# Another order for spreading inverse roots, for the first pair of tiles and for the first loads, in a cross-attention, self-attention and expert kernel

## The chip, the core and the metric

The kernel runs on one core of a Trainium2 chip. A core has five engines with instruction streams of their own: PE (TensorE, matrix products into the eight banks of PSUM), DVE (VectorE), ACT (ScalarE), POOL (GpSimd) and SP (SyncE, which here only starts transfers). They wait for each other by semaphores. The metric is the time of one execution in microseconds (us), as the median of several runs.

## The reference

`x` holds 32 sequences of 32 tokens with 512 channels; `ctx_768` holds 257 context rows of 384 channels for each sequence. Three layers follow each other, each with a residual:

```python
x = x + xattn(_layernorm(x), ctx_768, ...)     # cross-attention, one head
x = x + attn(_layernorm(x), ...)               # self-attention, 16 heads, rotary
x = x + ffn(_layernorm(x), ...)                # 8 experts, 2 per token

def xattn(modality1, modality2, ...):
    x1 = layernorm(modality1, ln1_g, ln1_b)
    x2 = layernorm(modality2, ln2_g, ln2_b)
    q = x1 @ Wq + bq
    k = x2 @ Wk + bk
    v = x2 @ Wv + bv
    scores = einsum('bqe,bke->bqk', q, k) * E ** (-0.5)
    ctx = einsum('bqk,bke->bqe', softmax(scores), v)
    return ctx @ Wo + bo
```

The change lies in the cross-attention and in the loads ahead of it.

## The kernel before

The 1024 tokens are eight tiles of 128 tokens (four sequences of 32 tokens each), worked on in four pairs of tiles. The program is written out by hand, one block for each engine; what stands in a block runs in that order, and each engine waits where the block says so. Nothing else sets the order.

The cross-attention never makes keys or values. It joins the weights first: `Wq` with `Wk` (folded with the norm's gain on DVE by `fold(e)`, lines L1078 to L1082, and multiplied on PE in L372, four row blocks `e`), and `Wv` with `Wo` (`join_values`, three products of four matmuls each, L422, into banks 6, 7 and 0; L427 is the same for the bias, into bank 1). Float32 products run as two records each in the trace.

For each pair of tiles PE then runs, in this order:

- `queries_T` (L365): the normalised tokens turned, into banks 0 and 1. Only for the first pair this stands between the products of the joined weights.
- `asked` (L443, float16 parts) and `asked_bias` (L458): queries times joined weights.
- `roots_spread` (L397, L399): the inverse standard deviation of each context row, computed on POOL (`inverse_root`, L1593) from DVE's statistics (`ctx_stats`, L1068 and L1071), is spread over the 32 tokens of its sequence. For each tile, sequence `b` has its own group of 32 columns of PE's array (`tile_position=(0, b * L)`) and its own 32 rows of bank `t`. Two products of 128 columns fill 256 keys; a product of one column fills the last key, by 32 of the 128 rows of the array.
- `sums_T` (L354) of the pair before, `context_scores` (L471), `context_result` of the pair before (L508, L511), `probs_T` (L354), `queries_T` of the next pair, and `context_sums` (L487, L492).

ACT copies the spread roots out of PSUM (`roots_out`, L793), scales the queries of a later pair (`queries_scaled`, L758 into `xn`) and cuts high parts of the joined values (L831). DVE takes the maximum of the scaled scores (`context_max`, L1131 to L1135), makes the weights of the left key and the reciprocal sums (`context_left_probs`, L1143 and L1145), cuts the low parts of the joined values (L1251), adds the bias rows (L1257 to L1261) and scales the turned weights (`probs_scaled`, L1154 and L1158). `query_stats` (L1037) is the statistics of a pair of token tiles; `query_second` and `query_shift` (L1103 to L1118) turn them into the factors that `queries_scaled` needs, with POOL's answer between them.

In the first pair PE also waits, before it turns the second pair's queries, until DVE has cut the last joined values (semaphore `m2_lo`) and has read the bias out of bank 1 (`bvo`), since both lie in banks that the queries overwrite:

```python
                if pair == 0:
                    pe.wait_ge(s["m2_lo"], CC)
                    pe.wait_ge(s["bvo"], 1)
```

Of the kernel before, what the change touches and what calls it, by code (L numbers as in the profile page):

```python
# [40 lines left out]
PASSES = ((0, 0), (0, 1), (1, 0))  # L41
W_PIECES = 4
PIECE = EXPERT // W_PIECES
ROW_SLOTS = 2
# [40 lines left out]
def program(nc, t_in, out):  # L85

    with ExitStack() as ctx:
# [81 lines left out]
        x1 = c.take(KC * 2 * P).bitcast(F16).rearrange("p (a k t) -> p a k t", a=2, k=KC)  # L169
        cv = c.take(2, DC)  # L170
        x2a = c.take(CC * 2 * P).bitcast(F16).rearrange("p (a k t) -> p a k t", a=2, k=CC)
        ctx_n = ctx_region[:, :].rearrange("p (s b c d) -> p s b c d", s=4, b=BT, c=2)
# [99 lines left out]
        def _(sp):  # L272
# [23 lines left out]

            sp.dma_start(x_tiles[:, 0:2], x_dram[:, 0:2]).then_inc(s["x_in0"], 16)
            sp.dma_start(ln2_rows, t_in["ln2_rows"]).then_inc(s["ln2_in"], 16)
            for e in range(KC):
                part = slice(e * P, (e + 1) * P)  # L300
                sp.dma_start(wkT[:, e, :], t_in["wkT"][part, :]).then_inc(qk_in[e], 16)
                sp.dma_start(wqT[:, e, :], t_in["wqT"][part, :]).then_inc(qk_in[e], 16)
            sp.dma_start(cols[:, :], t_in["cols"]).then_inc(s["cols_in"], 16)
            sp.dma_start(consts[:, :], t_in["consts"]).then_inc(s["const_in"], 16)
# [43 lines left out]
        def _(pe):  # L348
# [10 lines left out]
            def queries_T(pair):  # L359

                for t in range(2):
# [4 lines left out]
                    last.then_inc(s["x1T_ps"], 1)  # L366

            for e in range(KC):
                pe.wait_ge(qk_in[e], 32)
                pe.wait_ge(s["folded"], e + 1)  # L370
                for d in range(KC):
                    mm = nc.tensor.matmul(bank[2 + d][:, 0:DC + 1], wqT[:, e, d * P:(d + 1) * P], wkT[:, e, 0:DC + 1],  # L372
                                          start=(e == 0), stop=(e == KC - 1))
                    if e == KC - 1:
                        mm.then_inc(s["m1_ps"], 1)
                if e == 1:
                    pe.wait_ge(s["const_in"], 16)
                    queries_T(0)
# [7 lines left out]
            def roots_spread(pair):  # L386
# [5 lines left out]
                for t in range(2):  # L392
                    tile = 2 * pair + t
                    for b in range(BT):
                        rows_of, at = slice(b * L, (b + 1) * L), dict(start=True, stop=True, tile_position=(0, b * L), skip_group_check=True)
                        for c2 in range(2):
                            nc.tensor.matmul(bank[t][rows_of, c2 * P:(c2 + 1) * P],  # L397
                                             cx_rstd[:, tile % 4, 2 * b + c2:2 * b + c2 + 1].to_broadcast([P, L]), ident, **at)
                        mm = nc.tensor.matmul(bank[t][rows_of, KEYS - 1:KEYS],  # L399
                                              ident[0:B, tile * BT + b:tile * BT + b + 1].to_broadcast([B, L]), l_rstd[0:B, :], **at)  # L400
                    mm.then_inc(s["r_ps"], 1)
# [10 lines left out]
            def join_values():  # L412

                pe.wait_ge(s["vo_weights_in"], 32)
                for k in range(CC):
                    if k == 1:
                        pe.wait_ge(s["q_bias"], 1)
                        roots_spread(0)
                    if k == 2:
                        pe.wait_ge(s["r_out"], 2)  # L420
                    for e in range(KC):
                        mm = nc.tensor.matmul(bank[(6, 7, 0)[k]][:, :], wvT[:, e, k * P:(k + 1) * P], wo[:, e, :],  # L422
                                              start=(e == 0), stop=(e == KC - 1))
                    mm.then_inc(s["m2_ps"], 1)
                pe.wait_ge(s["bv_step"], KC + 1)
                for e in range(KC):
                    mm = nc.tensor.matmul(bank[1][:, :], bv_total[:, e:e + 1].to_broadcast([P, P]), wo[:, e, :],  # L427
# [316 lines left out]
        @block.scalar  # L744
        def _(act):
            act.wait_ge(s["cols_in"], 16)

# [70 lines left out]
            asked_bias_out()  # L818
            queries_scaled(1)
            roots_out(0)  # L820
            for pair in range(PAIRS):
# [4 lines left out]
                if pair + 1 == PAIRS:  # L826
                    cut_self_high(0)
                if pair == 0:
                    for k in range(CC):
                        act.wait_ge(s["m2_ps"], k + 1)  # L830
# [193 lines left out]
        def _(dve):  # L1024
# [23 lines left out]
            def x_at(tile):  # L1048
                return x[:, tile * D:(tile + 1) * D]

            count(nc.vector.memset(neg_half, -0.5), "route", wait=False)
            dve.wait_ge(s["x_in0"], 16)

# [40 lines left out]
            def query_stats(pair):  # L1094
                if pair:
                    dve.wait_ge((s["x_in1"], s["x_in"])[pair > 1], 16)
                norm_stats([x_at(2 * pair), x_at(2 * pair + 1)], stats, mv, ve, s["ln1_ve"])
# [22 lines left out]
            def queries_low(pair):  # L1120
                dve.wait_ge(s["x1_hi"], pair + 1)
                nc.vector.tensor_tensor(x1[:, 1], x1T, x1[:, 0], ALU.subtract).then_inc(s["x1_lo"], 1)

            def context_max(pair):
# [77 lines left out]

            query_stats(0)
            dve.wait_ge(s["ln2_in"], 16)
            fold(0)
            query_second(0)
            fold(1)
            first_query_scale()
            fold(2)
            fold(3)  # L1210
# [22 lines left out]
            nc.vector.tensor_tensor(bias16[:, 1, :], bias_of[:, 0:KC], bias16[:, 0, :], ALU.subtract).then_inc(s["left_bias"], 1)  # L1233
            ctx_stats(0)
            dve.wait_ge(s["bias_const_ps"], 1)
            nc.vector.tensor_copy(bias_of[:, KC:KC + 1], bank[5][:, 256:257]).then_inc(s["left_bias"], 1)
            ctx_stats(1)
            left_stats()
            query_stats(1)
            value_bias()  # L1240
            query_second(1)
            query_shift(1)
            for pair in range(PAIRS):
# [4 lines left out]
                if pair == 0:  # L1248
                    for k in range(CC):
                        dve.wait_ge(s["m2_hi"], k + 1)  # L1250
                        nc.vector.scalar_tensor_tensor(m2[:, 1, k, :], bank[(6, 7, 0)[k]][:, :], ln2_g_scaled[:, k:k + 1], m2[:, 0, k, :],  # L1251
                                                       ALU.mult, ALU.subtract).then_inc(s["m2_lo"], 1)
                    ctx_stats(2)
                    dve.wait_ge(s["rows_in"], 32)
# [6 lines left out]
                    nc.vector.scalar_tensor_tensor(bo16[32:64, :], row("bo")[32:64, :], W_SCALE, bo16[32:64, :],  # L1261
                                                   ALU.mult, ALU.subtract).then_inc(s["bvo"], 1)
                if pair:
                    context_residual(pair - 1, (0,))
                if pair + 2 < PAIRS:
                    query_stats(pair + 2)
# [505 lines left out]
```

## Time and profile before

| | us |
|---|---|
| median of three runs | 591.13 |
| lowest and highest | 587.52, 591.81 |
| profiled execution | 589.23 |
| its span, first to last instruction | 587.0 |
| PE busy in the span | 505.8 (86%) |
| DVE busy in the span | 382.0 (65%) |
| ACT, POOL busy | 252.2 (43%), 111.0 (19%) |

The span is 2.2 us shorter than the profiled execution's time. An engine's busy time is the time in which the trace shows an instruction of it; the chain that ended last is followed back from the last instruction to whatever released each one. The granted clock of PE is given as a share of 2.4 GHz: 1.00 is that, 0.50 is 1.2 GHz. The cross-attention takes the span from about 9 to 162 us; self-attention and the experts, which the change does not touch, take the rest.

### The profile page before, as it was taken

The page shows a single profiled execution, that of the slowest core. Times are in us where ns is not written, and L with a number is a line of the kernel's source. Part 1 is how long each engine was busy: PE and PEld are TensorE (multiplying, and loading weights), DVE is VectorE, ACT ScalarE, POOL GpSimd, SP SyncE. Part 2 cuts the span into 40 slices and gives each one's busy share as a digit, 9 for nine tenths or more (in the row PEclk, how much of TensorE's full clock was granted, in tenths as well). Part 3 has the DMA queues.
Part 4 walks back from the last instruction along what each step waited for, and adds up shares of the span by engine and source line. Part 5 has one row for each costly group of instructions (what it writes and reads, how often), then busy time and mean ns, then how long its engine had stood idle before and what let it go on. Part 6 is the DMA issues. An engine that isn't in the chain of part 4 may idle for free.

```text
span 587.0 us, 11022 instructions
## 1 busy us (share of the span) xinstructions
PE 505.8 (86%) x3598; PEld 288.7 (49%) x3599; DVE 382.0 (65%) x850; ACT 252.2 (43%) x391; POOL 111.0 (19%) x88
## 2 busy tenths in 40 slices
PE   3979699999889899986730799999999999999993
PEld 2745275564558486845430344445445444544441
DVE  5575848655897989888886566756562736673330
ACT  0403245354437848574620255454443525552120
POOL 1030311110505040400472001211211121121112
PEclk9999699999999999988755789999999999999997
DMA  8995148960003999153288158987585875745222
GB/s 321 401 392 232 55 167 321 366 242 1 0 1 136 380 380 342 38 167 121 86 289 304 44 180 225 286 260 218 113 259 126 220 216 154 251 72 90 54 54 37
DMA packets 56128, 111.56 MB, mean 190 GB/s; under 512 B 25216, under 2 KB 26272, under 8 KB 50976
## 3 DMA queue, kind: packets, MB, share of 16 engines
q1 hardware_dynamic: 25152, 87.64, 41.4%
q10 hardware_dynamic: 26640, 13.73, 9.6%
q0 software_dynamic: 4304, 9.77, 7.7%
q8 instruction: 20, 0.33, 0.2%
q14 instruction: 12, 0.10, 0.0%
HBM read 76.19 MB, written 29.43 MB: 180 GB/s over the span
## 4 chain that ended last, share of the span: by engine, by line
PE 72%; DVE 16%; issue 4%; DMA 3%; ACT 2%; POOL 2%; SPq 0%; ACTq 0%; POOLq 0%; DVEq 0%
PE bank L707 20%; PE bank L725 19%; PE bank L527 5%; PE bank L354 4%; PE bank L397 3%; PE bank L443 3%; PE bank L511 3%; PE bank L492 2%; PE bank L372 2%; PE bank L471 2%; PE bank L487 1%; DVE ctx_region L1309 1%; PE bank L604 1%; PE bank L422 1%; DMA routed_rows<-shared,ints 1%
## 5 line engine op out<-in xcount | busy, mean ns | idle before, releaser
L707 PE MATMUL bank<-wbuf,ctx_region 128*128 x504 | 116.7, 390 | 6.4 <-issue 5.4
L1443 DVE SCALAR_TENSOR_TENSOR wbuf<-ctx_region,wbuf 128x2048 f32 (+1 forms) x28 | 62.9, 2288 | 32.7 <-ACT wbuf L889 32.7
L1688 POOL DMA_INDIRECT out<-misc,ints x21 | 38.6, 1839 | 229.6 <-ACT misc L970 174.9
L707 PEld LDWEIGHTS bank<-wbuf,ctx_region 128*128 128x128 f16 x504 | 49.0, 100 | 66.3 <-issue 14.2
L889 ACT ACTIVATE wbuf<-ctx_region 128x2048 f32 (+1 forms) x28 | 51.9, 1902 | 29.4 <-issue 29.4
L1593 POOL TENSOR_TENSOR small<-small 128x2 f32<-128x2 f32 (+2 forms) x25 | 27.1, 1087 | 186.1 <-DVE small L1043 181.3
L725 PE MATMUL bank<-wbuf,actT 128*128 x264 | 58.8, 379 | 1.0 <-DVE actT L1553 1.0
L989 ACT ACTIVATE ctxT_region<-bank 128x512 f32<-128x512 f32 x42 | 25.1, 597 | 67.8 <-PE bank L707 67.8
L725 PE MATMUL bank<-wbuf,xn 128*128 x240 | 53.4, 379 | 0.0
L527 PE MATMUL bank<-ctx_region,wbuf 128*128 128x256 f16 x384 | 43.3, 273 | 3.7 <-DVE ctx_region L1195 3.7
L1547 DVE CAST ctxT_region<-ctxT_region 128x1024 f16<-128x1024 f32 x21 | 14.6, 694 | 42.9 <-ACT ctxT_region L989 42.9
L527 PEld LDWEIGHTS bank<-ctx_region,wbuf 128*128 128x128 f16 x384 | 37.2, 98 | 9.6 <-DVE ctx_region L1195 4.5
L725 PEld LDWEIGHTS bank<-wbuf,actT 128*128 128x128 f16 x264 | 25.8, 98 | 32.1 <-issue 1.2
L725 PEld LDWEIGHTS bank<-wbuf,xn 128*128 128x128 f16 x240 | 23.4, 98 | 28.4
L1549 DVE TENSOR_TENSOR ctxT_region<-ctxT_region 128x1024 f16<-128x1024 f32 x21 | 25.7, 1225 | 0.7
L354 PE MATMUL bank<-ident,ctxT_region 128*128 128x128 f16 x336 | 22.4, 219 | 2.1 <-DVE ctxT_region L1547 1.4
L354 PEld LDWEIGHTS bank<-ident,ctxT_region 128*128 128x128 f16 x336 | 20.4, 98 | 7.4 <-DVE ctxT_region L1547 1.9
L397 PE MATMUL bank<-consts,small 128*32 128x128 f32 x128 | 21.2, 291 | 3.0 <-POOL small L1593 3.0
L553 PE MATMUL bank<-wbuf,ctx_region 128*128 128x512 f16 x96 | 21.4, 379 | 0.0
L372 PE MATMUL bank<-wbuf 128*128 128x385 f32 x32 | 12.9, 566 | 9.5 <-DVE wbuf L1082 9.5
L994 ACT COPY actT<-bank 128x1024 f16<-128x1024 f16 x11 | 11.0, 1001 | 21.6 <-PE bank L354 21.6
L910 ACT COPY ctxT_region<-misc 32x512 f32<-32x512 f32 x32 | 19.7, 615 | 1.1 <-DVE misc L1354 0.8
(219 smaller groups left out, 809.3 us busy)
## 6 DMA issues: line engine op xcount, KB each, us to landing
ctx_region<-in_experts SPq DMA_DIRECT2D x28, 1024.0 KB, 5.3
routed_rows<-ctxT_region SPq DMA_DIRECT2D x1, 16900.0 KB, 50.7
ctxT_region<-in_ctxT SPq DMA_DIRECT2D x8, 1542.0 KB, 11.2
ctx_region<-in_ctx SPq DMA_DIRECT2D x8, 1536.0 KB, 9.1
ctx_region<-routed_rows ACTq DMA_DIRECT2D x23, 260.0 KB, 4.1
wbuf<-in_experts SPq DMA_DIRECT2D x4, 1024.0 KB, 4.8
out<-x ACTq DMA_DIRECT2D x8, 256.0 KB, 2.4
x<-in_x SPq DMA_DIRECT2D x2, 512.0 KB, 8.8
```

Of the source, the lines that this page charges most:

```text
L354: last = nc.tensor.transpose(dst[0:piece.shape[1], at:at + n], piece, identity[0:n, 0:n])
L372: mm = nc.tensor.matmul(bank[2 + d][:, 0:DC + 1], wqT[:, e, d * P:(d + 1) * P], wkT[:, e, 0:DC + 1], start=(e == 0), stop=(e == KC - 1))
L397: nc.tensor.matmul(bank[t][rows_of, c2 * P:(c2 + 1) * P], cx_rstd[:, tile % 4, 2 * b + c2:2 * b + c2 + 1].to_broadcast([P, L]), ident, **at)
L527: mm = nc.tensor.matmul(bank[first + e // 2][:, e % 2 * 256:e % 2 * 256 + 256], w[w_part][:, k, e * P:(e + 1) * P], xnT[:, x_part, k, :], ...
L707: mm = nc.tensor.matmul(bank[half][:, :], xgT[:, b, x_part, k * P:(k + 1) * P], w16[:, ds(at + (w_part + k * EH + half * 512), 512)], star ...
L725: mm = nc.tensor.matmul(bank[5 + b][:, :], hT[b][:, h_part, k * P:(k + 1) * P], w16[:, ds(at + (w_part + W2_AT + k * D), D)], start=(k == ...
L889: nc.scalar.activation(w16[:, ds(at + (HIGH + n * PIECE), PIECE)], src_[:, n * PIECE:(n + 1) * PIECE], ACT.Copy, scale=W_SCALE).then_inc(s ...
L989: nc.scalar.activation(h[:, half * 512:half * 512 + 512], bank[half][:, :], ACT.Silu, scale=1.0 / W_SCALE).then_inc(s["h"], 1)
L1443: nc.vector.scalar_tensor_tensor(w16[:, ds(at + (LOW + n * PIECE), PIECE)], src_[:, piece], W_SCALE, w16[:, ds(at + (HIGH + n * PIECE), PI ...
L1549: tt(h16[:, 1, :], h, h16[:, 0, :], ALU.subtract).then_inc(s["h_lo"], 1)
L1593: nc.gpsimd.tensor_tensor(out_, in_, neg_half[0:parts, 0:n], ALU.pow).then_inc(s[f"{name}_rstd"], 1)
L1688: nc.gpsimd.indirect_dma_start(out, bass.IndirectOffsetOnAxis(idx[:, slot_no:slot_no + 1].bitcast(U32), axis=0), y_out[:, slot_no, :], Non ...
```

## The change

Six edits, all in the cross-attention's part of the program:

1. `roots_spread` runs, for a tile, first the eight products of 128 columns with the column group changing at each product, then the four products of one column.
2. In `join_values` the first pair's spreading stands ahead of the third joined product and no longer ahead of the second; the bias product (now `join_biases`) stands between the spreading and the third joined product.
3. On DVE, in the first pair: the second pair's root arithmetic goes behind the maximum and the left weights; the low parts of the joined values, the third tile's statistics and the next tokens' statistics are put in another order. On ACT the second pair's queries are scaled behind the first pair's exponentials.
4. SP starts the first two tiles of `x` behind the first row blocks of the weights; DVE folds the first block before it takes the tokens' statistics.
5. Twelve products of zeros stand ahead of PE's first weights, written into bank 6, with the zeros set by DVE at its start.
6. ACT runs one exponential of two columns ahead of its first wait, so its function table is loaded there.

```diff
@@ PE @@
+            pe.wait_ge(s["route"], 1)
+            for n in range(SPARE):
+                nc.tensor.matmul(bank[6][:, :], zeros16[:, 0:P], zeros16, start=True, stop=True)
             for e in range(KC):
                 pe.wait_ge(qk_in[e], 32)
...
                 for t in range(2):
                     tile = 2 * pair + t
+                    for c2 in range(2):
+                        for b in range(BT):
+                            i = 2 * b + c2
+                            nc.tensor.matmul(bank[t][b * L:(b + 1) * L, c2 * P:(c2 + 1) * P],
+                                             cx_rstd[:, tile % 4, i:i + 1].to_broadcast([P, L]), ident,
+                                             start=True, stop=True, tile_position=(0, b * L), skip_group_check=True)
                     for b in range(BT):
-                        rows_of, at = slice(b * L, (b + 1) * L), dict(start=True, stop=True, tile_position=(0, b * L), skip_group_check=True)
-                        for c2 in range(2):
-                            nc.tensor.matmul(bank[t][rows_of, c2 * P:(c2 + 1) * P],
-                                             cx_rstd[:, tile % 4, 2 * b + c2:2 * b + c2 + 1].to_broadcast([P, L]), ident, **at)
-                        mm = nc.tensor.matmul(bank[t][rows_of, KEYS - 1:KEYS],
-                                              ident[0:B, tile * BT + b:tile * BT + b + 1].to_broadcast([B, L]), l_rstd[0:B, :], **at)
+                        i = tile * BT + b
+                        mm = nc.tensor.matmul(bank[t][b * L:(b + 1) * L, KEYS - 1:KEYS],
+                                              ident[0:B, i:i + 1].to_broadcast([B, L]), l_rstd[0:B, :],
+                                              start=True, stop=True, tile_position=(0, b * L), skip_group_check=True)
                     mm.then_inc(s["r_ps"], 1)
...
                     if k == 1:
                         pe.wait_ge(s["q_bias"], 1)
+                    if k == 2:
                         roots_spread(0)
-                    if k == 2:
-                        pe.wait_ge(s["r_out"], 2)
+                        join_biases()
...
+            def join_biases():
+
                 pe.wait_ge(s["bv_step"], KC + 1)
+                pe.wait_ge(s["r_out"], 2)
@@ SP @@
-            sp.dma_start(x_tiles[:, 0:2], x_dram[:, 0:2]).then_inc(s["x_in0"], 16)
             sp.dma_start(ln2_rows, t_in["ln2_rows"]).then_inc(s["ln2_in"], 16)
...
                 sp.dma_start(wqT[:, e, :], t_in["wqT"][part, :]).then_inc(qk_in[e], 16)
+                if e == 0:
+                    sp.dma_start(x_tiles[:, 0:2], x_dram[:, 0:2]).then_inc(s["x_in0"], 16)
@@ ACT @@
+            act.wait_ge(s["route"], 1)
+            nc.scalar.activation(q_bias, neg_half[:, 0:2], ACT.Exp)
             act.wait_ge(s["cols_in"], 16)
...
             asked_bias_out()
-            queries_scaled(1)
             roots_out(0)
...
                 if pair == 0:
+                    queries_scaled(1)
                     for k in range(CC):
                         act.wait_ge(s["m2_ps"], k + 1)
@@ DVE @@
+            nc.vector.memset(zeros16, 0.0)
             count(nc.vector.memset(neg_half, -0.5), "route", wait=False)
-            dve.wait_ge(s["x_in0"], 16)
...
-            query_stats(0)
             dve.wait_ge(s["ln2_in"], 16)
             fold(0)
+            query_stats(0)
+            fold(1)
             query_second(0)
-            fold(1)
+            fold(2)
             first_query_scale()
-            fold(2)
             fold(3)
...
             ctx_stats(0)
+            ctx_stats(1)
+            left_stats()
             dve.wait_ge(s["bias_const_ps"], 1)
             nc.vector.tensor_copy(bias_of[:, KC:KC + 1], bank[5][:, 256:257]).then_inc(s["left_bias"], 1)
-            ctx_stats(1)
-            left_stats()
+            value_bias()
             query_stats(1)
-            value_bias()
-            query_second(1)
-            query_shift(1)
...
                 context_max(pair)
                 context_left_probs(pair)
                 if pair == 0:
-                    for k in range(CC):
-                        dve.wait_ge(s["m2_hi"], k + 1)
-                        nc.vector.scalar_tensor_tensor(m2[:, 1, k, :], bank[(6, 7, 0)[k]][:, :], ln2_g_scaled[:, k:k + 1], m2[:, 0, k, :],
-                                                       ALU.mult, ALU.subtract).then_inc(s["m2_lo"], 1)
-                    ctx_stats(2)
+                    query_second(1)
+                    query_shift(1)
+                    ctx_stats(2, (0,))
+                    values_low(0)
                     dve.wait_ge(s["rows_in"], 32)
                     dve.wait_ge(s["bvo_ps"], 1)
...
+                    values_low(1)
+                    ctx_stats(2, (1,))
+                    query_stats(2)
+                    values_low(2)
```

`values_low(k)` is the cut that stood in the removed loop, for one `k`.

On PE, from the joined values to the transposed weights of the first pair, the program had this order (the products L397 and L399 stand there eight times in turn, of which two are shown):

```order
L422 MATMUL bank<-wbuf 128x512 x4
L397 MATMUL bank<-consts,small 32x128 x2
L399 MATMUL bank<-small,consts 32x1
L397 MATMUL bank<-consts,small 32x128 x2
L399 MATMUL bank<-small,consts 32x1
L422 MATMUL bank<-wbuf 128x512 x8
L427 MATMUL bank<-wbuf,small 128x512 x4
```

In the changed kernel, at the same place:

```order
L432 MATMUL bank<-wbuf 128x512 x8
L403 MATMUL bank<-consts,small 32x128 x8
L408 MATMUL bank<-small,consts 32x1 x4
L403 MATMUL bank<-consts,small 32x128 x8
L408 MATMUL bank<-small,consts 32x1 x4
L441 MATMUL bank<-wbuf,small 128x512 x4
L432 MATMUL bank<-wbuf 128x512 x4
```

The spreading (L397 and L399, now L403 and L408) has moved behind the second joined product, and the bias product (L427, now L441) ahead of the third. In a tile the 128-column products stand together, and so do the one-column products.

On DVE, in the first pair, behind the left weights (L1143, L1145, in the changed kernel L1163, L1165), the order before was:

```order
L1145 RECIPROCAL small<-small 128x1
L1251 SCALAR_TENSOR_TENSOR wbuf<-bank,small,wbuf 128x512 x3
L1068 BN_STATS small<-ctx_region 128x6 x4
L1071 BN_STATS small<-ctx_region 128x6 x4
L1042 BN_AGGR small<-small 128x2 x8
L1043 TENSOR_SCALAR small<-small 128x8
L1257 TENSOR_TENSOR rows<-bank,rows 64x512
L1259 TENSOR_SCALAR bo<-rows 64x512
L1261 SCALAR_TENSOR_TENSOR bo<-rows,bo 32x512
L1037 BN_STATS small<-x 128x6 x2
```

And in the changed kernel (root arithmetic L1124 and L1133, low parts L1141, bias rows L1274 to L1278):

```order
L1124 TENSOR_TENSOR small<-small 128x2
L1133 SCALAR_TENSOR_TENSOR small<-small 128x2
L1084 BN_STATS small<-ctx_region 128x6 x4
L1141 SCALAR_TENSOR_TENSOR wbuf<-bank,small,wbuf 128x512
L1274 TENSOR_TENSOR rows<-bank,rows 64x512
L1276 TENSOR_SCALAR bo<-rows 64x512
L1278 SCALAR_TENSOR_TENSOR bo<-rows,bo 32x512
L1141 SCALAR_TENSOR_TENSOR wbuf<-bank,small,wbuf 128x512
L1087 BN_STATS small<-ctx_region 128x6 x4
L1058 BN_AGGR small<-small 128x2 x8
L1059 TENSOR_SCALAR small<-small 128x8
L1053 BN_STATS small<-x 128x6 x2
```

Behind the last row come the end of the tokens' statistics and the third low part (L1141), then the scaling of the turned weights. The root arithmetic has moved in from ahead of the maximum, and the last low part has moved to the end of this stretch.

## Rows read from the trace of the kernel before

**Rows 1.** The page: the chain that ended last, its share by line.

```profile
PE bank L707 20%; PE bank L725 19%; PE bank L527 5%; PE bank L354 4%; PE bank L397 3%; PE bank L443 3%; PE bank L511 3%; PE bank L492 2%; PE bank L372 2%; PE bank L471 2%; PE bank L487 1%; DVE ctx_region L1309 1%; PE bank L604 1%; PE bank L422 1%; DMA routed_rows<-shared,ints 1%
```

**Rows 2.** The chain in order of time: start us, us, what.

```profile
47.60 7.08 PE bank L422 x16
...
64.97 1.64 PE bank L487 x2
...
79.08 0.55 PE bank L397 x4
...
84.68 0.80 PE bank L354 x6
...
88.54 2.05 PE bank L511 x9
...
103.62 0.55 PE bank L397 x4
```

**Rows 3.** Timeline of PE: start, us, line, tiles, forms, count [idle before].

```profile
33.89 3.68 PE L422 MATMUL bank<-wbuf 128*128 128x512 f32 x8
40.55 0.60 PE L397 MATMUL bank<-consts,small 128*32 128x128 f32 x4 [2.98 <-POOL small L1593]
...
61.43 1.75 PE L365 MATMUL bank<-consts,xn 128*128 128x128 f32 x8 [2.68 <-issue]
...
73.55 4.95 PE L443 MATMUL bank<-shared,wbuf 128*128 128x256 f16 x36
...
85.41 2.81 PE L471 MATMUL bank<-ctxT_region,misc 128*32 128x257 f32 x48
...
95.25 1.50 PE L492 MATMUL bank<-ctx_region,misc 128*32 128x384 f32 x16
...
98.94 4.10 PE L443 MATMUL bank<-shared,wbuf 128*128 128x256 f16 x36
```

**Rows 4.** Timeline of DVE, same columns, first and second pair.

```profile
7.56 0.56 DVE L1078 SCALAR_TENSOR_TENSOR wbuf<-wbuf,actT 128x385 f32<-128x385 f32 x1 [1.77 <-DMA wbuf<-in_wqT]
...
42.72 0.16 DVE L1103 TENSOR_TENSOR small<-small 128x2 f32<-128x2 f32 x1
...
46.34 0.43 DVE L1131 TENSOR_TENSOR misc<-bank,misc 128x257 f32<-128x257 f32 x1 [1.90 <-ACT misc L793]
...
48.04 0.43 DVE L1131 TENSOR_TENSOR misc<-bank,misc 128x257 f32<-128x257 f32 x1 [0.37 <-ACT misc L793]
...
50.19 0.16 DVE L1145 RECIPROCAL small<-small 128x1 f32<-128x1 f32 x1
...
55.42 0.75 DVE L1251 SCALAR_TENSOR_TENSOR wbuf<-bank,small,wbuf 128x512 f16<-128x512 f32 x1 [2.68 <-ACT wbuf L831]
56.09 1.93 DVE L1068 BATCH_NORM_STATS2 small<-ctx_region 128x6 f32<-128x384 f32 x4
...
60.65 0.68 DVE L1257 TENSOR_TENSOR rows<-bank,rows 64x512 f32<-64x512 f32 x1
...
62.53 1.29 DVE L1037 BATCH_NORM_STATS2 small<-x 128x6 f32<-128x512 f32 x2
...
64.24 0.42 DVE L1154 TENSOR_TENSOR misc<-bank,small 128x256 f32<-128x256 f32 x1
...
108.68 0.17 DVE L1043 TENSOR_SCALAR small<-small 128x8 f32<-128x8 f32 x1
```

**Rows 5.** Timeline of ACT, same columns, first pair.

```profile
44.48 1.52 ACT L758 ACTIVATE xn<-x,small 128x512 f32<-128x512 f32 x2 [10.09 <-DVE small L1118]
45.91 0.35 ACT L793 COPY misc<-bank 128x257 f32<-128x257 f32 x1
```

**Rows 6.** The issue of wo by SP; its size and us to landing.

```profile
10.99 9.17 SPq L277 DMA_DIRECT2D wbuf<-in_wo  x1
...
wbuf<-in_wo SPq DMA_DIRECT2D x1, 1024.0 KB, 22.3
```

**Rows 7.** Stretch: us, busy (instructions) by engine, PE's clock, DMA, GB/s.

```profile
61.70:75.30 13.60, 11.81 (x53) 4.51 (x52) 10.05 (x34) 5.43 (x13) 3.75 (x4) 0.50 0.32 115
```

More of the change, by code:

```diff
@@ L42 @@
 W_PIECES = 4
+SPARE = 12
 PIECE = EXPERT // W_PIECES
@@ L170, in program @@
         cv = c.take(2, DC)
+        zeros16 = cv.rearrange("p t d -> p (t d)").bitcast(F16)[:, 0:512]
         x2a = c.take(CC * 2 * P).bitcast(F16).rearrange("p (a k t) -> p a k t", a=2, k=CC)
@@ L1094, in query_stats @@
             def query_stats(pair):
-                if pair:
-                    dve.wait_ge((s["x_in1"], s["x_in"])[pair > 1], 16)
+                dve.wait_ge((s["x_in0"], s["x_in1"], s["x_in"])[min(pair, 2)], 16)
                 norm_stats([x_at(2 * pair), x_at(2 * pair + 1)], stats, mv, ve, s["ln1_ve"])
@@ L1122, in queries_low, with values_low @@
                 nc.vector.tensor_tensor(x1[:, 1], x1T, x1[:, 0], ALU.subtract).then_inc(s["x1_lo"], 1)
+            def values_low(k):
+                dve.wait_ge(s["m2_hi"], k + 1)
+                nc.vector.scalar_tensor_tensor(m2[:, 1, k, :], bank[(6, 7, 0)[k]][:, :], ln2_g_scaled[:, k:k + 1], m2[:, 0, k, :],
+                                               ALU.mult, ALU.subtract).then_inc(s["m2_lo"], 1)
             def context_max(pair):
@@ L1262, in _ @@
                                                    ALU.mult, ALU.subtract).then_inc(s["bvo"], 1)
+                    values_low(1)
+                    ctx_stats(2, (1,))
+                    query_stats(2)
+                    values_low(2)
                 if pair:
                     context_residual(pair - 1, (0,))
-                if pair + 2 < PAIRS:
+                if pair and pair + 2 < PAIRS:
                     query_stats(pair + 2)
```

## The prediction

> **What bounds the kernel now.** I read the page first: of the chain that ended last, the products that spread the inverse roots (L397) are 3% by themselves [rows 1]. Then the chain in order of time for the first 120 us, for the places where PE's sequence hangs on another engine [rows 2]. It hangs once for long: PE spreads the first pair's roots at 40.55, runs L422 from 47.60, and L487 starts only at 64.97. The PE timeline shows the idle stretch, 2.68 us ahead of L365 at 61.43, and that what follows is slow: L443 takes 4.95 us at 73.55 and 4.10 at 98.94 [rows 3]. The DVE timeline shows who holds PE up: from 46.34, when ACT has delivered the first spread roots, DVE works through its own queue (maximum, low halves of the joined values, statistics, bias) until 64.9 [rows 4]. So the first pair is bound by DVE's queue, which starts when the first roots come out. In the next pairs PE has hardly a gap; a shorter PE step there is time gained until DVE's queue is late.
>
> **Part 1: the start.** DVE's first fold waited 1.77 us for a transfer [rows 4] that now has the 512 KB of x behind it instead of ahead. PE's first weights come 1 to 2 us earlier. The twelve products of zeros fill PE before that: nine of 512 columns take 2.05 us at full clock [rows 2], so twelve at half clock take some 5.5 and are done near 7, before the first fold is at 8. ScalarE's table load moves ahead of its first wait. I cost all of this at a gain of 0.5 us. What hides the rest is the load of wo, issued at 10.99 and landed 22.3 us later, at 33.3 [rows 6]: L422 needs it. PE came there at 33.89 without idling [rows 3]; now it comes near 32 and waits. Moving x changes nothing in the bytes ahead of wo. Ends: 0 and 0.6; without that cover it would be up to 2.
>
> **Part 2: where the first roots stand.** Two L422 products now go ahead of them: 33.4 + 7.1 (sixteen records [rows 2]) = 40.5, against 40.55 before, when POOL's root came last after 2.98 us of idle [rows 3]. The roots start when they did; PE's idle time is filled with work that came later.
>
> **Part 3: the spreading.** Before, each column group did two 128-column products (four records, 0.55 us) and a one-column product, 0.70 us a group, 5.60 a pair at full clock (79.08 to 84.68) [rows 2]. Now neighbours lie in different groups. The trace has that pattern twice: L492, 384 columns, 16 records in 1.50 us, 94 ns each; L471, 257 columns, 48 in 2.81, 59 ns each [rows 3]. That is 0.23 to 0.24 ns a column, so 128 columns should cost 30 ns: 16 x 0.030 = 0.48 us a tile. The one-column products are 8 records, between 25 ns (an estimate: a third) and 75 ns (two take 0.15 now): I take 0.3 us. Another 0.11 us a tile is left for the change of shape. That makes 0.9 us a tile, 1.8 a pair, a saving of 3.8. Ends: L471's 59 ns and the slow one-column price give 3.3 a pair (2.3 saved); a quarter of a lone record and the quick price give 1.3 (4.3 saved). I take 3.8, as L492 has the same loop over groups.
>
> The Trainium skill (TensorE: Matmul & The Clock Gate, Part 3: Packing small matmuls) gives three products in different column groups 2.38 times the speed of the same in turn. By that ratio, 0.79 a group, a record costs some 34 ns and the sum below is 0.5 us smaller.
>
> **Part 4: DVE's queue in the first pair.** First roots out at 40.5 + 0.9 + 0.35 for ACT's copy [rows 5] = 41.7, not 46.3. Then by DVE's new order, with [rows 4]: maximum and left weights of both tiles, 46.34 to 50.35 less the 0.37 waited, 3.6: 45.3. The second pair's root arithmetic, moved here from ahead of it, with POOL's answer, 42.72 to 44.48 [rows 4, 5], 1.8: 47.1. Half of the third tile's statistics, 1.9: 49.0. ACT needs 1.5 for xn [rows 5] and some 0.7 for the first cut, so DVE waits to 49.3. Low half 0.7, bias rows 1.9, low half 0.7, other half of the statistics 2.7, statistics of x 1.7, last low half 0.7: 57.7. Only then may PE turn the next queries (L365), since that cut frees bank 0. PE is idle from 50.3 (roots to 42.3, copy, L427 and the third product at 3.5 each, transposes 0.8), so I take L365 at half clock as at 61.43, 1.8 us: L487 starts at 59.5; DVE's scaled weights (0.7) are there at 58.4. Against 64.97: **5.5 us earlier**. Ends: 4.2 (one more us waited on ACT) and 6.5 (L365 at full clock, so that 58.4 decides).
>
> **Part 5: the clock.** It was at half from 61.7 to 75.3 [rows 7], after an idle time of 2.6 us, and came back 1.8 us into L443. The idle time is now 7 us, so half clock again; when it ends is open. Ends: as before (0), or not within L443 (twice 4.1 instead of 4.95, 3.3 lost). I take 0.9, nearer the row.
>
> **Part 6: later pairs.** Three more spreadings, 3 x 3.8 = 11.4. Late next is DVE: in the second pair it ends the seventh tile's statistics at 108.85 [rows 4], 5.2 us after the roots began (103.62 [rows 2]). With the shorter roots the sums could be cut 2.8 us after that beginning; DVE comes 2.4 later, and after the transposes PE has only L471 (2.8 [rows 3]) to cover this and the cut's 1.0: one us lost. In the first pair those statistics end before the roots, in the third there are none. ACT's copies and the transfers stay ahead.
>
> **Sum.** -5.5 + 0.9 - 11.4 + 1.0 = -15.0 (part 1 lies inside the 5.5). The profiled execution took 589.23 (span 587.0), 1.9 below the median of 591.13: 574.2 on its own basis, 576.1 on the median's. I say **575**. Ends of the sum: about -19 with everything good, -7 with slow spreading and late clock: 568 to 584.
>
> **Rivals.**
> *The spreading does not overlap* (the change does not do what it says). Each record keeps 0.138 us; only changes of shape go, 0.4 us a pair. The second tile's roots then come out at 46 and hold DVE 2.9 us longer: -2.6 + 0.9 - 1.2 = -2.9, 587 to 588. For it: L397 records stand 0.138 us apart now. Against it: L471 and L492. Chance 0.05. The Trainium skill (same page and part, on what overlaps) states that a weight load overlaps running products only where the row group differs, and here every product uses all rows. By that rule this rival holds; the 59 and 94 ns a record of the trace speak against the rule.
>
> *The wait for wo costs the clock.* PE idles 1.3 us before L422. If the clock falls there as at 61.7, L422 loses about 1.7 us and all behind it moves: 577. For it: the gap of 2.68 us had half clock behind it; against it: this one is half as long. Chance 0.2.
>
> *DVE is late in every pair.* 2 us lost in each of three instead of 1 in one: 580. For it: DVE's waits there are short; against it: only the second pair has seventh-tile statistics to do. Chance 0.1.
>
> *Slower: half clock stays.* PE's idle time from 50.3 to 57.7 leaves the clock at half and L443 does not bring it back, as 61.7 to 75.3 was half with PE busy 11.81 of 13.6 us [rows 7]. Each us of half clock costs half a us, so it is slower than before from 30 us more of it, past about 102. With all of the next pair at half (some 21 us more, and the 3.3 of part 5): 599. Against it: 1.8 us of L443 sufficed before. Chance 0.03.
>
> **Numbers.** Forecast 0.62; rivals 0.05, 0.2, 0.1, 0.03. The range leaves out the first and the last and some tails. A measurement of this kernel tells about 1%, 5.9 us, from no change: faster means below 585.2. Forecast, wo and DVE lie below it but for tails: 0.90 faster, 0.07 the same, 0.03 slower.
>
> **What would show it.** In the changed kernel's profile: the spreading about 1 us a tile, with records some 30 ns apart; DVE's first maximum near 41.8; PE idle before the joined values (their start near 33.4) and about 7 us before the second pair's queries are turned; the first context sums near 59.5; under 2 us from the last bias product to the transposes of the sums. Wrong would be records 0.1 us apart, half clock beyond 80, or DVE's first maximum after 44.

## The result, and the profile after

| | before | changed |
|---|---|---|
| median of ten runs, us | 591.0 | 573.1 |
| lowest and highest | 587.52, 593.78 | 570.38, 574.23 |
| ratio of the two, 95% interval | | 0.9701 (0.9674 to 0.9728) |
| profiled execution, us | 589.23 | 574.96 |
| its span | 587.0 | 573.2 |

The changed kernel is 3.0% faster, against a forecast of 575 and a range of 568 to 584. The medians stand 17.9 us apart and the two profiled executions 14.3, since the one of before lies 1.8 below its median and the one of after 1.9 above. The traces are compared with each other, so they have 14 us to explain. In all that follows a median is of all runs of a kernel, and a ratio leaves out the runs over 1.5% above its fastest: two of the kernel before (592.98 and 593.21) and one of 1310.0 us in the kernel with all rows.

Timeline of PE, changed kernel (start, us, line, tiles, forms, count, [idle before <-releaser]):

```profile
1.19 4.45 PE L373 MATMUL bank<-shared 128*128 128x512 f16 x12 [1.19 <-DVE small L1068]
7.94 4.52 PE L378 MATMUL bank<-wbuf 128*128 128x385 f32 x8 [2.30 <-DVE wbuf L1098]
...
24.09 5.76 PE L457 MATMUL bank<-shared,wbuf 128*128 128x256 f16 x36
30.41 2.81 PE L485 MATMUL bank<-ctxT_region,misc 128*32 128x257 f32 x48 [0.56 <-ACT misc L774]
...
35.37 8.80 PE L432 MATMUL bank<-wbuf 128*128 128x512 f32 x16 [1.24 <-DMA wbuf<-in_wo]
44.11 0.65 PE L403 MATMUL bank<-consts,small 128*32 128x128 f32 x16
44.68 0.24 PE L408 MATMUL bank<-small,consts 32*32 32x1 f32 x8
...
61.16 1.97 PE L368 MATMUL bank<-consts,xn 128*128 128x128 f32 x8 [7.16 <-DVE wbuf L1141]
63.06 1.64 PE L501 MATMUL bank<-misc 32*128 32x384 f32 x2
...
71.65 4.70 PE L457 MATMUL bank<-shared,wbuf 128*128 128x256 f16 x36
...
76.86 0.64 PE L403 MATMUL bank<-consts,small 128*32 128x128 f32 x16
...
78.34 0.88 PE L357 MATMUL bank<-consts,shared 128*128 128x128 f32 x6
...
103.57 0.39 PE L522 MATMUL bank<-bo,two_rows 64*128 64x512 f16 x1 [1.19 <-DVE shared L1192]
...
138.66 5.41 PE L541 MATMUL bank<-ctx_region,wbuf 128*128 128x256 f16 x48 [1.25 <-DVE ctx_region L1215]
```

The last line is the first product of self-attention; in the kernel before it is this one:

```profile
151.91 5.41 PE L527 MATMUL bank<-ctx_region,wbuf 128*128 128x256 f16 x48 [1.25 <-DVE ctx_region L1195]
```

Timeline of DVE, the first maximum and the first scaled weights of the first pair:

```profile
45.45 0.43 DVE L1151 TENSOR_TENSOR misc<-bank,misc 128x257 f32<-128x257 f32 x1 [5.69 <-ACT misc L809]
...
61.02 0.42 DVE L1174 TENSOR_TENSOR misc<-bank,small 128x256 f32<-128x256 f32 x1
```

Stretches of the changed kernel (us, then busy by engine in the order PE, PE's weight loads, DVE, ACT, POOL; then PE's granted clock, DMA share, GB/s):

```profile
7.90:11.40 3.50, 3.46 (x6) 1.96 (x7) 2.25 (x8) 0.00 (x0) 0.42 (x1) 0.52 1.05 389
25.20:28.50 3.30, 3.30 (x18) 2.35 (x16) 3.30 (x8) 0.00 (x0) 0.00 (x0) 0.50 1.05 364
35.40:38.70 3.30, 3.30 (x4) 1.48 (x5) 3.20 (x15) 0.26 (x1) 1.92 (x2) 0.50 1.03 392
59.30:72.90 13.60, 11.74 (x50) 4.64 (x51) 9.36 (x33) 4.93 (x12) 4.19 (x4) 0.50 0.30 103
```

Where the 14 us are, place by place. A pair's spreading took 5.60 from its first record to the transposes behind it (79.08 to 84.68 [rows 2]); now it takes 1.48 (76.86 to 78.34). Three later pairs give 3 x 4.12 = 12.4, and 1.19 goes back where the second pair's first result waits for DVE. The first pair gives only 1.9: L501 starts at 63.06, where L487 started at 64.97 [rows 2]. From its first roots to L501 are 18.95 us where 24.42 were, 5.5 less, but the roots start at 44.11 where they started at 40.55 [rows 3], because the load of `wo` came late and the joined values then ran at half clock. The stretch at half clock behind it is there as before [rows 7].

### The profile page after: what moved, and what is told of

It reads as the page before. It is cut to its first block, busy times and chain, and to the rows that moved or that the text cites. A ratio compares the mean times of both kernels' runs of the same rounds, so it can differ in the third digit from the quotient of the medians.

```text
span 573.2 us, 11048 instructions
## 1 busy us (share of the span) xinstructions
PE 494.8 (86%) x3610; PEld 279.3 (49%) x3611; DVE 381.9 (67%) x851; ACT 253.0 (44%) x392; POOL 110.9 (19%) x88
## 4 chain that ended last, share of the span: by engine, by line
PE 67%; DVE 15%; DMA 6%; issue 4%; ACT 3%; POOL 2%; SPq 2%; ACTq 0%; POOLq 0%; DVEq 0%
PE bank L721 20%; PE bank L739 19%; PE bank L541 6%; PE bank L357 4%; DMA wbuf<-in_wo 4%; PE bank L525 3%; PE bank L506 2%; PE bank L567 2%; PE bank L432 2%; PE bank L457 2%; DMA routed_rows<-shared,ints 1%; PE bank L618 1%; DVE ctx_region L1330 1%; PE bank L501 1%; DVE small L1087 1%
## 5 line engine op out<-in xcount | busy, mean ns | idle before, releaser
L721 PEld LDWEIGHTS bank<-wbuf,ctx_region 128*128 128x128 f16 x504 | 48.9, 100 | 65.7 <-issue 13.3
L1005 ACT ACTIVATE ctxT_region<-bank 128x512 f32<-128x512 f32 x42 | 25.1, 597 | 67.2 <-PE bank L721 67.1
L774 ACT ACTIVATE shared<-bank,cols 128x256 f32<-128x256 f32 x16 | 7.7, 562 | 31.0 <-PE bank L368 31.0
L618 PE MATMUL bank<-wbuf,actT 128*128 128x512 f16 x64 | 16.8, 411 | 2.8 <-DVE small L1400 2.8
```

Of the source, the lines that this page charges most:

```text
L618: nc.tensor.matmul(bank[4 + t][:, :], ao[:, 0, t, k, :], swo16[:, w_part, k, :], start=(k == 0 and w_part == 0), stop=False)
L721: mm = nc.tensor.matmul(bank[half][:, :], xgT[:, b, x_part, k * P:(k + 1) * P], w16[:, ds(at + (w_part + k * EH + half * 512), 512)], star ...
L1005: nc.scalar.activation(h[:, half * 512:half * 512 + 512], bank[half][:, :], ACT.Silu, scale=1.0 / W_SCALE).then_inc(s["h"], 1)
```

## The experiments

### Which edit gives the gain

Three kernels share the runs of the kernel before on one chip. The first is the kernel before with edit 1 alone, the loops of `roots_spread`.

```diff
-for b in range(BT):
-    for c2 in range(2): ...            # 128 columns
-    ...                                # one column
+for c2 in range(2):
+    for b in range(BT): ...            # 128 columns
+for b in range(BT): ...                # one column
```

> The kernel before with the new order of the spreading alone (edit 1); the first pair's order and the start stay as before. Theory: the spreading carries nearly the whole gain, also in the first pair, because there DVE's queue starts when the first spread roots come out. Three later pairs 3 x 4.1 = 12.4 less 1.2 for DVE in the second; in the first pair the roots still start near 40.5, but DVE's first maximum comes at about 41.8 instead of 46.3 and the third joined product 5.5 earlier: the first context sums start near 59 instead of 64.97. About 574 (-17). Rival (the new order of the first pair is what frees it): only the later pairs' 11.2 come, about 580, first sums not before 63.

Measured: 572.33, ratio 0.9685 (0.9650 to 0.9720). The second is the changed kernel with the old loops put back (the diff in reverse).

> The changed kernel with the old order inside the spreading alone. Theory: the later pairs lose 12.4 and get DVE's 1.2 back, the first pair loses some 3.4 as the second tile's roots come out that much later: about 588. Rival (first pair's order carries the rest): 581 to 583, the first sums as early as in the changed kernel (63).

Measured: 587.73, ratio 0.9948 (0.9912 to 0.9983). The third is the changed kernel without edits 4 to 6.

```diff
-for n in range(SPARE): nc.tensor.matmul(bank[6][:, :], zeros16[:, 0:P], zeros16, ...)
-nc.scalar.activation(q_bias, neg_half[:, 0:2], ACT.Exp)
+sp.dma_start(x_tiles[:, 0:2], ...)     # first of all again, with query_stats(0) ahead of fold(0)
```

> The changed kernel without the start's edits: x first, DVE's statistics of x ahead of the first fold, no products of zeros, no early exponential. Theory: the start is covered by wo's landing, so nothing is lost; wo lands at 33.3 again and not 35.3 if it was the new order of transfers that delayed it, and the time is 571 to 573. Rival (the start carries part of the gain): 575 or more. Rival (wo's landing only differs from run to run): 573 with wo between 33 and 36.

Measured: 571.75, ratio 0.9682 (0.9646 to 0.9717). So edit 1 gives the gain by itself. The other five together give 0.5% where edit 1 is left out, and beside it nothing that these runs can tell (0.9685 without them, 0.9701 with them); the start gives nothing. In the third kernel's trace the roots start at 40.62, as the prediction had it, and the sums where it had them, at 59.57:

```profile
40.62 0.64 PE L399 MATMUL bank<-consts,small 128*32 128x128 f32 x16
...
59.57 1.64 PE L497 MATMUL bank<-misc 32*128 32x384 f32 x2
```

Timeline of PE in the first kernel, edit 1 alone:

```profile
40.12 0.64 PE L397 MATMUL bank<-consts,small 128*32 128x128 f32 x16 [2.98 <-POOL small L1597]
...
60.60 1.64 PE L491 MATMUL bank<-misc 32*128 32x384 f32 x2 [2.42 <-DVE misc L1162]
...
77.31 0.39 PE L512 MATMUL bank<-bo,two_rows 64*128 64x512 f16 x1 [0.48 <-DVE shared L1176]
```

Edit 1 alone brings the first sums 4.4 us forward, from 64.97 [rows 2] to 60.60. The new order of the first pair then shortens the way from the first roots to the sums from 20.48 us to 18.95, but PE idles 7.16 us on it, and the half clock behind that lasts 13.6 us where edit 1 alone has 6.8 (57.8 to 64.6). From the first roots to the first context result it is 37.77 us with the new order and 37.19 without it. That the clock takes back what the order gives is argued from these stretches; edit 1 alone with that idle time filled was not run.

### Why the spreading became short

The prediction's reason was that neighbours now lie in different column groups. The first kernel here goes back to group after group, but leaves the one-column products behind all eight others. It stands on the kernel with the start undone and PE's idle time filled, which is described below, as does the next.

```diff
-for c2 in range(2):
-    for b in range(BT): ...            # 128 columns
+for b in range(BT):
+    for c2 in range(2): ...            # 128 columns
 for b in range(BT): ...                # one column
```

> The kernel with the start undone and the fill, with only the two inner loops of the spreading exchanged: both products of a column group follow each other, then the next group; the one-column products stay behind all eight. Theory (it is the turn through the column groups that lets records run side by side, four at a time, while records of one group follow each other at 0.109 us): the 16 records of a tile take about 1.4 us instead of 0.57, a tile some 1.6 to 1.8 instead of 0.74, the pair 3.3 to 3.5 instead of 1.5; four pairs lose up to 8 us, less where DVE is waited for anyway (1.2 and 1.7 us in two pairs): 573. Rival (the gain comes from doing away with the changes between 128-row and 32-row products): 0.74 a tile and 567.7.

Measured: 568.74, ratio 0.9629 (0.9590 to 0.9669); the same kernel with the groups in turn took 568.68 on the same chip. Timeline of PE, second pair:

```profile
68.75 0.66 PE L398 MATMUL bank<-consts,small 128*32 128x128 f32 x16
69.35 0.24 PE L403 MATMUL bank<-small,consts 32*32 32x1 f32 x8
69.52 0.66 PE L398 MATMUL bank<-consts,small 128*32 128x128 f32 x16
...
70.28 0.87 PE L355 MATMUL bank<-consts,shared 128*128 128x128 f32 x6
```

1.53 us a pair against 1.48: the theory fell, as the program's order among the groups does not matter. In this trace four records start within 0.04 us (68.755 to 68.795) and the next four 0.13 us after the first four, much as in the changed kernel. Records of one group alone start 0.11 to 0.13 us apart in the kernel before, which points to different column groups running side by side in either order; the trace does not name a record's group. What is left is the one-column product between the others, which uses 32 rows of the array (`32*32`) where they use 128 (`128*32`). The next kernel has the old order, with that product over all 128 rows.

```diff
 for b in range(BT):
     for c2 in range(2): ...            # 128 columns
-    nc.tensor.matmul(..., ident[0:B, i:i + 1].to_broadcast([B, L]), l_rstd[0:B, :], **at)
+    nc.tensor.matmul(..., ident[:, i:i + 1].to_broadcast([P, L]), ident[:, i:i + 1], **at)
```

> The kernel with the start undone and the fill, with the spreading in the old inner order again (for each column group its two products of 128 columns and then its product of one column), but the one-column product now uses all 128 rows of the array, with a column of the identity on both sides, instead of 32 rows; so the last key's root is 1 here and is not the reference's. Theory (a change between products of 128 rows and of 32 rows lets PE run empty, eight times a tile in the old order; nothing else in that order costs): the records of the groups run side by side as in the other orders, 0.8 to 1.0 us a tile and 1.6 to 2.0 a pair, time 569. Rival (three products in a row in one column group, or a one-column product between the others, are what cost, whatever rows they use): 2.8 us a tile and 5.6 a pair as in the kernel before, so 4 us more in each pair less what DVE makes PE wait, 581.

Measured: 569.99, ratio 0.9655 (0.9588 to 0.9722); without the run of 1310.0 the median of the other three is 569.10. Timeline of PE, second pair:

```profile
68.54 0.65 PE L398 MATMUL bank<-consts,small 128*32 128x128 f32 x6
69.00 0.20 PE L401 MATMUL bank<-consts 128*32 128x1 f32 x2
69.03 0.41 PE L398 MATMUL bank<-consts,small 128*32 128x128 f32 x4
69.25 0.20 PE L401 MATMUL bank<-consts 128*32 128x1 f32 x2
69.28 0.41 PE L398 MATMUL bank<-consts,small 128*32 128x128 f32 x4
...
70.86 0.87 PE L355 MATMUL bank<-consts,shared 128*128 128x128 f32 x6
```

2.32 us a pair: nearer the theory (1.6 to 2.0) than the rival (5.6). This spreading differs from that of the kernel before in the rows and the operands of the one-column product alone. So in the old order the step from 128 rows to 32 and back, sixteen times a pair, costs 5.60 - 2.32 = 3.28 us, 0.2 each on average; the remaining 0.8 goes with the one-column products' place between the others, as the groups start 0.25 us apart there. The Trainium skill (TensorEngine Tiling (Array Packing), Tiling Modes, Key Properties) states that changing the tiling mode, not just the tile, drains TensorE. The runs agree in that each change costs 0.2 us; that TensorE runs empty at it they do not show directly.

### The load of wo

The changed kernel waited for `wo` in its trace. It ran again beside two variants: `x` loaded first (with the statistics first), and six products of zeros ahead of the wait.

```diff
+sp.dma_start(x_tiles[:, 0:2], ...)     # ahead of ln2_rows again; not behind the first weights
```

```diff
+for n in range(6): nc.tensor.matmul(bank[6][:, :], zeros16[:, 0:P], zeros16, ...)
 pe.wait_ge(s["vo_weights_in"], 32)
```

> The changed kernel itself once more, for a second trace of it beside the next three. In its first trace the load of wo landed at 35.3 us, PE waited 1.2 us for it and the joined values ran 8.8 us with the clock at half from 35.4 to 38.8. If moving x behind the first weights is what delays wo (theory), wo lands at 35 again, and the time is 573. If that was the one run (rival), wo lands at 33 to 34 here as it did before the change, the joined values take 7.1 us, and the median is still 573.

> The changed kernel with x loaded first again, and the tokens' statistics taken ahead of the first fold, as in the kernel before; the zeros and the early table load stay. Theory (x behind the first weights pushes wo back, and the idle time there takes the clock to half): wo lands at 33.0, the joined values begin without a drop of the clock, time 571.7, about what undoing all of the start gave. Rival (the landing of wo varies by itself): wo lands anywhere from 33 to 35.5 and the time is 573, as the changed kernel's.

> The changed kernel with six products of zeros (512 columns, into a bank that the joined values overwrite) ahead of PE's wait for wo. Theory (the wait itself costs nothing that matters, the drop of the clock behind it costs some 1.7 us): clock full through the joined values, these 7.1 us, time 571.4. Rival (what the joined values lose is covered by DVE's queue or lost elsewhere): 573, no difference to the changed kernel.

Measured: 572.45, 572.19 and 573.30, ratios 0.9717 (0.9675 to 0.9759), 0.9722 (0.9682 to 0.9762) and 0.9738 (0.9697 to 0.9779): not to be told apart. In the traces `wo` landed at 35.07, 32.78 and 32.85. Over all traces of this case it landed between 32.58 and 33.38 in the nine with `x` first, and at 32.85, 33.15, 34.38, 35.07 and 35.33 in the five with `x` behind the first weights. So the order can delay it by 2 us and does not always. Most of the delay lies ahead of the transfer: SP issued it at 10.29 to 10.99 in the nine and at 11.02 to 12.55 in the five, and from issue to landing it took 21.5 to 22.9 us in all. What makes SP late stays open. The third kernel did not meet the wait that it was to cover, so what the drop of the clock there costs was not measured alone. Nor does a wait for `wo` always bring the drop: PE waited 1.24 and 2.95 us in the changed kernel's two traces and the clock fell; it waited 1.16 us with the old loops and 1.45 with the idle time filled (below), and the joined values took 7.13 us at full clock.

### The clock, and DVE's queue

28 products of zeros behind the transposed weights of the first pair fill PE's idle time of 7.2 us, first in the changed kernel, then with the start undone, twice.

```diff
 probs_T(pair)
 if pair == 0:
+    for n in range(28): nc.tensor.matmul(bank[2][:, :], zeros16[:, 0:P], zeros16, ...)
     pe.wait_ge(s["m2_lo"], CC)
```

> The changed kernel with 28 more products of zeros (512 columns, into bank 2) behind the first pair's turned weights, where PE idled from 54.0 to 61.2. Theory: the half clock from 59 to 73 follows from that idle time; with PE busy it stays at 2.4 GHz, the queries, sums and joined queries of that pair lose 1.0 + 4.1 + 0.6 = 5.7, of which DVE takes back about 1.1 at the fifth tile's statistics: about 568.5. Rival (the clock falls anyway): 573 and half clock from about 60. Rival (DVE bounds that pair in any case): full clock, but 572.

> The changed kernel with edits 4 to 6 undone (x first, statistics first, no zeros ahead of the first weights, no early table load; 571.75 in an earlier job) and with 28 products of zeros in PE's idle time behind the transposed weights of the first pair. Theory (the start is worth nothing, the fill keeps the clock full where it was half from 54.5 to 64.8): the first context sums begin at 58.7 instead of 59.6, the second pair's first products follow at full clock, and DVE is late instead at the first context result by about 1 us: 570.2, the same as the changed kernel with the fill alone (570.18). Rival (the start is worth something once the clock is kept up): 571.5, over 1 us above that.

> The kernel with the start undone and 28 products of zeros once more, for the comparison on one chip with the next two. It took 567.68 in the job before, 0.9651 of the kernel before the change. Theory (the clock stays full from the first products to the end of the cross-attention whenever the fill is there): 567.7, ratio 0.965, no half clock before 150 us in this trace either. Rival (that run was lucky with the clock): 570 or more.

Measured: 570.18, 567.68 and 568.68, ratios 0.9640 (0.9596 to 0.9684), 0.9651 (0.9610 to 0.9692) and 0.9644 (0.9607 to 0.9682). On the chip of the second, the changed kernel took 572.45. Stretch and PE timeline of the second:

```profile
12.40:155.00 142.60, 132.95 (x1187) 78.96 (x1186) 112.56 (x326) 62.49 (x132) 26.13 (x19) 1.00 0.60 230
```

```profile
39.69 0.64 PE L398 MATMUL bank<-consts,small 128*32 128x128 f32 x16
...
57.78 0.91 PE L496 MATMUL bank<-misc 32*128 32x384 f32 x2
...
73.21 0.39 PE L517 MATMUL bank<-bo,two_rows 64*128 64x512 f16 x1 [1.20 <-DVE shared L1187]
```

The clock is full from 12.4 to 155. From the first roots to the first context result are 33.52 us here and 37.77 in the changed kernel (44.11 to 81.88): 4.25 less, although PE now waits 1.20 for DVE at its end; with the fill alone it is 33.52 too. So the half clock after the first pair, which the kernel before had too [rows 7], was worth some 4 us, and DVE is next. The last kernel takes the last low part out of DVE's way:

```diff
 values_low(1)
-ctx_stats(2, (1,)); query_stats(2); values_low(2); probs_scaled(0)
-ctx_stats(3, (0,)); queries_low(1); ctx_stats(3, (1,))
+values_low(2); probs_scaled(0); ctx_stats(2, (1,)); queries_low(1); query_stats(2); ctx_stats(3)
```

> The kernel of the run before this one, with the last low part of the joined values cut directly behind the second on DVE, the turned weights scaled next, and the second half of the third tile's statistics and the next tokens' statistics behind these; 15 products of zeros instead of 28, as the idle time is shorter. Theory (over the first two pairs DVE has no idle time to give, so the wait only moves): the second pair's queries are turned at 52.4 instead of 56.8 and the first sums begin at 53.4 instead of 57.8, 4.4 earlier; but the fourth tile's statistics now end near 63.9, PE waits some 2 us for its roots, and the cut of the first sums comes near 72.2, so the first context result begins 1.0 earlier than at 73.2: 566.7. Rival (the place of the last cut is what costs, as the prediction's part on DVE's queue says): all 4.4 are won, 563.3.

Measured: 567.04, ratio 0.9606 (0.9561 to 0.9651), beside 568.68 for the one before it. PE timeline and stretch:

```profile
67.67 1.08 PE L398 MATMUL bank<-consts,small 128*32 128x128 f32 x16 [3.27 <-POOL small L1612]
```

```profile
66.50:73.20 6.70, 5.53 (x70) 3.59 (x74) 4.88 (x20) 2.73 (x6) 1.68 (x2) 0.50 0.12 46
```

The sums begin 13.9 us after the roots instead of 18.1, and PE then waits 3.27 us for the next roots, and the clock falls to half in that wait (66.4). The first result comes 33.9 us after the roots, against 33.5: the wait has moved, as the theory had it, and the clock fell in it, which the theory had not. These last versions beat the kernel before, and on the one chip where the changed kernel ran beside one of them its fastest run took 570.57 and the slowest of the other 569.41; among themselves they are not told apart.

## Why the prediction was right, and where it was not

**Part 1, the start.** The value was right within the noise (0.5 said; undoing it leaves 0.9682 beside 0.9701, the intervals overlapping), the step behind it was not. PE did begin the first asked product 1.6 us earlier, 24.09 for 25.66, but the clock fell at 25.1 and the context scores began at 30.41 for 30.31. "What hides the rest is the load of wo, landed at 33.3": it landed at 35.33. The bytes ahead of it were the same; its issue came at 12.55 instead of 10.99 [rows 6].

**Part 2, the roots at 40.5.** Missed by 3.6 us in this execution: 2.0 from `wo` (the joined values began at 35.37, 33.4 said) and 1.6 from half clock under them (8.74 us to the roots, 7.1 said). That is the rival *the wait for wo costs the clock*, to which I gave 0.2; it happened in this trace and in the second one, and its price, 577 or 14 us off the kernel before, is what the two profiled executions show (14.3). Where `wo` came in time, the roots began between 39.69 and 41.56 (40.62 in the third kernel).

**Part 3, the spreading.** The term was under-sized: 3.8 us a pair said, 4.12 measured, inside its ends; 16 records in 0.57 us are 36 ns each (30 said). Its reason was wrong. "Now neighbours lie in different groups" plays no part: group by group costs the same 1.5, so the overlap that I read off L492 and L471 is there, but not because of the order. And the rival *the spreading does not overlap* priced the changes of shape at 0.4 us a pair, where they cost 3.3. The rows that I read as slow records (0.138 us each) were groups of four, held apart by the 32-row products between them; with these over 128 rows the next group started after 0.25 us instead of 0.70. The Trainium skill (TensorE: Matmul & The Clock Gate, Part 3: Packing small matmuls) was weighed there twice. The 34 ns a record, worked out from its ratio, agree with the 36 measured. Its rule that a weight load overlaps only where the row group differs does not agree: all sixteen records use all 128 rows, and their weight loads, some 0.11 us each, lie in the same 0.57 us.

**Part 4, DVE's queue.** The chain was right, its start was not. From the first roots to L501 I had 19.0 us (40.5 to 59.5); the trace has 18.95 (44.11 to 63.06), and the kernel with the start undone 18.95 too (40.62 to 59.57). PE waits 7.16 us for L1141, as said. The 5.5 us became 1.9 by part 2 alone. What this part did not ask is how much the new order gives beside the new spreading: edit 1 alone begins the sums 4.4 us earlier, and in time the order added nothing.

**Part 5, the clock.** +0.9 said, -0.25 measured: the full clock came back 1.25 us into L457 (4.70 us), not 1.8. The term was small because half clock stood on both sides; as a whole that stretch is worth 4 us.

**Part 6, the later pairs.** Right: in this trace DVE is late in the second pair alone, by 1.19 us (1.0 said).

**The sum.** With the measured sizes: -1.9 - 0.25 - 12.4 + 1.2 = -13.3, and self-attention begins 13.25 us earlier (138.66 for 151.91); the spans differ by 13.8, and the 0.5 behind that point is not explained here. I had -15.0: the first pair over-sized by 3.6, the clock put at 1.15 too dear, the later pairs under-sized by 0.8. Half clock did not stay, so the rival on the slower side did not come; DVE was late in one pair, not in each. That the median lies only 1.9 below the forecast is in part luck: the errors of the terms partly cancel, and the medians stand 3.6 us farther apart than the two traces that this sum explains.

## What to carry to other kernels

Put products of TensorE that use the same number of the array's rows behind each other: the order of their column groups cost nothing here, each change between 128 and 32 rows 0.2 us. Work out a chain from its first link by differences (18.95 us in trace after trace), and treat the start of that link as uncertain where it hangs on a load. Where an engine idles behind another's full queue, moving up the item that it waits for may only move the wait to the next one, as it did here. And look at the clock behind a wait: here an idle time of 7 us had 13.6 us of half clock behind it, and filling it with products of zeros was worth some 4 us.

## What the runs showed of the hardware, unexpected

Products of zeros do raise the clock: it rose at 4.64 under them, and their starts lie 0.43 us apart up to there and 0.22 behind it. It fell again at 8.05, just as the first weights began after 2.30 us without work, and was at half until 11.46. It also fell at 25.1 with PE busy, behind L388, whose 24 records have one column each; in the kernel before, and in the changed kernel's second trace, that sequence ran without a drop, and in the kernel with the last low part moved, whose start is undone, the same drop came (its 36 products behind that sequence took 5.76 us, as in the changed kernel). So it comes and goes between executions, and what brings it stays open.
